# Attention scores from two rounded 32-bit parts on 48 rows, two heads in the two halves of the array

### What is the reference?

```python
q = _heads(x @ Wq + bq)
k = _heads(x @ Wk + bk)
v = _heads(x @ Wv + bv)
att = jnp.einsum('bhqd,bhkd->bhqk', q, k) * scale
att = jnp.where(causal[None, None], att, -jnp.inf)
y = jnp.einsum('bhqk,bhkd->bhqd', jax.nn.softmax(att, axis=-1), v)
...
attc = jnp.einsum('bhqd,bhkd->bhqk', qc, kc) * scale
y = y + jnp.einsum('bhqk,bhkd->bhqd', jax.nn.softmax(attc, axis=-1), vc)
```

### What was edited?

q and k are split into two parts that are rounded to float32r, a 32-bit type that TensorE takes as it is. Three products of parts are stacked, 48 rows, and with two rows for the maximum 50. Heads 0 and 1 of a group lie on partitions 0 to 63, heads 2 and 3 on 64 to 127. The units come in an order in which a score matmul and the unit matmul behind it lie in different halves. The causal mask of a self unit becomes two matmuls on 64 rows each. In the projections ScalarE writes the first part and VectorE the second.

```diff
-NSPLIT = 3
-PAIR_ROWS = 6 * D
+NSPLIT = 2
+LANES = 2
+LANE = P // LANES
+LH = GH // LANES
+PAIR_ROWS = 3 * D
 SHIFT_ROWS = NSPLIT
+DEPTH = PAIR_ROWS + SHIFT_ROWS
...
-Q_STACK = [0, 1, 2, 0, 1, 0]
-K_STACK = [0, 0, 0, 1, 1, 2]
+Q_STACK = [0, 0, 1]
+K_STACK = [0, 1, 0]
...
-        self.q_self, self.k_self = sb("q_self", [P, GH, T], BF16), sb("k_self", [P, GH, T], BF16)
-        self.q_cross, self.k_cross = sb("q_cross", [P, GH, T], BF16), sb("k_cross", [P, GH, TC], BF16)
+        self.q_self, self.k_self = sb("q_self", [P, LH, T], F32), sb("k_self", [P, LH, T], F32)
+        self.q_cross, self.k_cross = sb("q_cross", [P, LH, T], F32), sb("k_cross", [P, LH, TC], F32)
...
-    for r, p in enumerate(parts):
-        sp.dma_start(dst[r * D:(r + 1) * D], rows[n, p]).then_inc(loaded, 16)
+    for lane in range(LANES):
+        for r, p in enumerate(parts):
+            at = lane * LANE + r * D
+            sp.dma_start(dst[at:at + D], rows[n, p][:, lane * LH:(lane + 1) * LH, :]).then_inc(loaded, 16)
+
+def rounded(t):
+    return t.bitcast(F32R)
...
-                    act.activation(proj[:, s % 2, :], ps_split[s % S_PSUM][:, :], ACT.Identity, bias=bias)
-                    act.activation(parts[:, s % PARTS, 0, :], ps_split[s % S_PSUM][:, :], ACT.Identity, bias=bias)\
-                       .then_inc(part1, 1)
-                    if s:
-                        second_part(s - 1)
+                    act.activation(rounded(parts[:, s % PARTS, 0, :]), ps_split[s % S_PSUM][:, :], ACT.Identity,
+                                   bias=bias).then_inc(part1, 1)
...
-                        dve.tensor_tensor(rest[:, s % 2, :], proj[:, s % 2, :], parts[:, s % PARTS, 0, :],
-                                          ALU.subtract).then_inc(rest1, 1)
-                        if s:
-                            third_part(s - 1)
+                        dve.scalar_tensor_tensor(rounded(parts[:, s % PARTS, 1, :]), ps_split[s % S_PSUM][:, :],
+                                                 b_col[job[1]][:, job[2]:job[2] + 1], parts[:, s % PARTS, 0, :],
+                                                 ALU.add, ALU.subtract).then_inc(part2, 1)
...
+LANE_0, LANE_1 = range(LH), range(LH, GH)
+UNIT = []
+for _a, _b in zip(LANE_0, LANE_1):
+    UNIT += [(_b, 0), (_b, 3), (_a, 1), (_a, 2), (_b, 1), (_b, 2), (_a, 0), (_a, 3)]
+for _a, _b in zip(LANE_0, LANE_1):
+    for _t in range(QT):
+        UNIT += [(_b, _t), (_a, _t)]
+
+def lane_rows(head, n):
+    at = head // LH * LANE
+    return slice(at, at + n)
...
-                    pe.matmul(out[:, 0:(t + 1) * P], q, k_self[slot][0:PAIR_ROWS, h, 0:(t + 1) * P],
+                    half = lane_rows(h, LANE)
+                    pe.matmul(out[:, 0:(t + 1) * P], q, rounded(k_self[slot][rows, h % LH, 0:(t + 1) * P]),
                               start=True, stop=False)
-                    pe.matmul(out[:, t * P:(t + 1) * P], ident_h[:, :], mask_q[:, :],
+                    pe.matmul(out[:, t * P:(t + 1) * P], mask_rows[half, LANE:LANE + P], mask_q[half, 0:P],
+                              start=False, stop=False)
+                    pe.matmul(out[:, t * P + LANE:(t + 1) * P], mask_rows[half, 0:P], mask_q[half, 0:LANE],
                               start=False, stop=True).then_inc(unit_ready, 1)
...
                     ins = pe.matmul(ps_max[u % 2][:, c * T:(c + 1) * T], q,
-                                    k_cross[slot][0:PAIR_ROWS, h, c * T:(c + 1) * T], start=True, stop=True)
+                                    rounded(k_cross[slot][rows, h % LH, c * T:(c + 1) * T]), start=True, stop=True)
...
             def scores(n, step, h, slot):
+                rows = lane_rows(h, DEPTH)
...
-                    ins = pe.matmul(out[:, :], k_cross[slot][0:last, h, off:off + P], q_cross[slot][0:last, h, :],
-                                    start=True, stop=True)
+                    ins = pe.matmul(out[:, :], rounded(k_cross[slot][rows, h % LH, off:off + P]),
+                                    rounded(q_cross[slot][rows, h % LH, :]), start=True, stop=True)
...
                     for h in range(GH):
                         scores(n, step, h, slot)
-                        for u in fill[h]:
-                            unit(n + 1, u, 1 - slot)
+                        if nxt and step < KS:
+                            unit(n + 1, units_of_step(step)[h], 1 - slot)
+                        elif nxt:
+                            unit(n + 1, units_of_step(step)[h // 2], 1 - slot, (h % 2,))
...
-    scr = {n: nc.dram_tensor(f"scr_{n}", [B, H, D, NSPLIT, TC if n == "kc" else T], BF16).ap()
+    scr = {n: nc.dram_tensor(f"scr_{n}", [B, H, D, NSPLIT, TC if n == "kc" else T], F32).ap()
```

More of the change, by code:

```diff
@@ L7 @@
 F32 = mybir.dt.float32
+F32R = mybir.dt.float32r
 BF16 = mybir.dt.bfloat16
@@ L98, in sb @@
             return ctx.enter_context(nc.sbuf_tensor(f"{name}{slot}", shape, dt))
-        self.q_self, self.k_self = sb("q_self", [P, GH, T], BF16), sb("k_self", [P, GH, T], BF16)
-        self.q_cross, self.k_cross = sb("q_cross", [P, GH, T], BF16), sb("k_cross", [P, GH, TC], BF16)
+        self.q_self, self.k_self = sb("q_self", [P, LH, T], F32), sb("k_self", [P, LH, T], F32)
+        self.q_cross, self.k_cross = sb("q_cross", [P, LH, T], F32), sb("k_cross", [P, LH, TC], F32)
         self.values = sb("values_in", [P, STEPS, GH * D], F32)
+        self.ones_set = ctx.enter_context(nc.semaphore(f"ones_set{slot}"))
         self.self_loaded = ctx.enter_context(nc.semaphore(f"self_loaded{slot}"))
@@ L105, in __init__, with set_ones @@
         self.values_loaded = ctx.enter_context(nc.semaphore(f"values_loaded{slot}"))
[L107 to L112, removed]
+    def set_ones(self, eng):
+        for t in (self.k_self, self.k_cross):
+            for lane in range(LANES):
+                rows = slice(lane * LANE + LANE // 2, (lane + 1) * LANE)
+                eng.memset(t[rows].rearrange("p j t -> p (j t)"), 1.0).then_inc(self.ones_set, 1)
     def load_self(self, sp, scr, n):
@@ L151, with build_projections @@
 assert NS % S_PSUM == 0 and NS % PARTS == 0 and NV % V_RUN == 0 and NS % 2 == 0 and NV % V_PSUM == 0
-def build_projections(nc, a, scr, first_stacks, ones_set):
+def build_projections(nc, a, scr, first_stacks):
     with ExitStack() as ctx:
@@ L246, in _ @@
                 sp.wait_ge(value_stored[i], 16 * (1 + 1))
+            sp.wait_ge(first_stacks.ones_set, 2 * LANES)
             first_stacks.load_self(sp, scr, 0)
@@ L268, in _ @@
             pool.wait_ge(ident_ready, 2)
-            first_stacks.set_ones(pool, ones_set, 0)
+            first_stacks.set_ones(pool)
         @block.scalar
         def _(act):
-            act.sem_inc(part1, S_PSUM)
             act.sem_inc(xT_copied, 1)
@@ L316, in _ @@
         def _(dve):
-            dve.sem_inc(rest1, 2)
-            dve.sem_inc(part3, 2)
+            dve.sem_inc(part2, S_PSUM)
             dve.sem_inc(value_copied, V_PSUM)
@@ L403, in _ @@
                         _, name, m, blk = job
-                        pe.wait_ge(part1, b * NS + s + 1)
+                        pe.wait_ge(part2, b * NS + s + 1)
                         out = ps_split[s % S_PSUM][:, :]
@@ L453 @@
 BANK_OF[BANK_JOBS[-1]] = 1
+LANE_0, LANE_1 = range(LH), range(LH, GH)
[5 more added lines that the diff above has]
+        UNIT += [(_b, _t), (_a, _t)]
+assert len(UNIT) == UNITS and QT == 4
+def lane_rows(head, n):
+    at = head // LH * LANE
+    return slice(at, at + n)
 def units_of_step(k):
@@ L476, in build_attention @@
         ident = sb("ident_b", [P, P])
-        ident_h = sb("ident_bh", [P, P], BF16)
+        mask_rows = sb("mask_rows", [P, LANE + P], BF16)
         mask_q = sb("mask_q", [P, P], BF16)
         neg_max = [sb(f"neg_max{i}", [P, GH * QT]) for i in range(2)]
-        neg_rest = [sb(f"neg_rest{i}", [P, GH * QT]) for i in range(2)]
-        neg_parts = [sb(f"neg_parts{i}", [P, NSPLIT, GH * QT], BF16) for i in range(2)]
-        shift_rows = [sb(f"shift_rows{i}", [ROWS, P], BF16) for i in range(2)]
+        neg_parts = [sb(f"neg_parts{i}", [P, LANES, NSPLIT, LH * QT]) for i in range(2)]
+        shift_rows = [sb(f"shift_rows{i}", [ROWS, P]) for i in range(2)]
         probs = [sb(f"probs{i}", [P, GH, T]) for i in range(2)]
@@ L494, in rows_bank @@
         def rows_bank(kind):
-            return bank(("rows", kind))[:, :].bitcast(BF16)[0:ROWS, 0:P]
+            return bank(("rows", kind))[0:ROWS, 0:P]
         def max_bank(u):
@@ L526, in _ @@
         def _(sp):
+            sp.wait_ge(stacks[1].ones_set, 2 * LANES)
             stacks[1].load_self(sp, scr, 1)
@@ L551, in _ @@
             pool.memset(ident[:, :], 0.0).then_inc(split_step, 1)
-            pool.memset(ident_h[:, :], 0.0).then_inc(split_step, 1)
+            pool.memset(mask_rows[:, :], 0.0).then_inc(split_step, 1)
             pool.memset(mask_q[:, :], 0.0).then_inc(split_step, 1)
             pool.wait_ge(split_step, 3)
-            for t in (ident, ident_h):
```

(91 more changed lines are left out.)

30 lines of the change are left out of this document (5 added, 25 removed).

### Where does the old version spend its time?

How to read it: one execution, slowest core, us unless ns; L and a number is a source line. 1 busy time by engine, 2 the same in 40 slices (tenths; PEclk the granted TensorE clock), 3 DMA queues, 4 the chain that set the end, 5 groups by cost and what they waited for, 6 DMA issues and landing times. The chain is left out here.

```text
span 1039.4 us, 19557 instructions
## 1 busy us (share of the span) xinstructions
PE 928.4 (89%) x4907; PEld 438.0 (42%) x4908; DVE 639.7 (62%) x1037; ACT 531.7 (51%) x1070; POOL 267.7 (26%) x522
## 2 busy tenths in 40 slices
PE   6999389999999999999999999977647999999994
PEld 4555123333333333333333333216644666666662
DVE  5886587777777787778777877604681323233331
ACT  5775326677777777777777777773201111111110
POOL 2000121221122112211221122204002555545452
PEclk9999659999999999999999999998656999999997
DMA  5778731642555246423552265005200222222221
GB/s 195 260 257 232 257 53 32 133 96 50 101 112 114 52 79 132 101 47 96 112 124 49 71 132 142 1 1 167 102 1 20 42 49 41 45 45 44 47 41 20
DMA packets 71947, 96.07 MB, mean 92 GB/s; under 512 B 10865, under 2 KB 56689, under 8 KB 70897
## 3 DMA queue, kind: packets, MB, share of 16 engines
q1 hardware_dynamic: 63184, 84.85, 31.7%
q0 software_dynamic: 8736, 10.92, 6.6%
HBM read 63.72 MB, written 31.59 MB: 92 GB/s over the span
## 5 line engine op out<-in xcount | busy, mean ns | idle before, releaser
L682 DVE TENSOR_REDUCE neg_max<-ps_max 128x1 f32<-128x1024 f32 (+4 forms) x512 | 416.8, 854 | 104.1 <-PE ps_max L731 68.9
L658 ACT ACTIVATE probs<-ps_bank 128x512 f32<-128x512 f32 (+3 forms) x768 | 382.4, 545 | 168.2 <-PE ps_bank L761 89.4
L777 PE MATMUL ps_sum<-probs,values 128*32 128x512 f32 (+3 forms) x1536 | 184.8, 553 | 2.4 <-ACT probs L658 1.0
L761 PE MATMUL ps_bank<-q_cross,k_cross 99*128 99x512 bf16 x512 | 181.5, 382 | 6.0 <-DMA k_cross<-scr_kc 3.7
L731 PE MATMUL ps_max<-k_cross,q_cross 96*128 96x512 bf16 x512 | 159.5, 394 | 2.3 <-DVE neg_max L682 1.6
L1443 PE MATMUL ps_gate<-w_gate,xT_e 128*128 x312 | 150.3, 605 | 1.1 <-ACT xT_e L1400 1.1
L1403 ACT ACTIVATE gelu<-ps_gate 128x512 f32<-128x512 f32 x39 | 23.3, 597 | 181.9 <-PE ps_gate L1443 181.9
L761 PEld LDWEIGHTS ps_bank<-q_cross,k_cross 99*128 99x128 bf16 x512 | 48.5, 96 | 156.1 <-ACT probs L658 86.5
L1421 DVE TENSOR_SCALAR y_out<-ps_y,slot_weight 128x256 f32<-128x256 f32 x39 | 18.9, 484 | 123.5 <-PE ps_y L1459 123.5
L722 PE MATMUL ps_max<-k_self,q_self 96*128 96x128 bf16 (+3 forms) x256 | 77.0, 313 | 15.7 <-POOL mask_q L559 15.5
L757 PE MATMUL ps_bank<-q_self,k_self 99*128 99x512 bf16 (+3 forms) x256 | 77.2, 311 | 13.1 <-ACT probs L658 6.7
(11 more groups left out here) (199 smaller groups left out, 927.1 us busy)
## 6 DMA issues: line engine op xcount, KB each, us to landing
k_cross<-scr_kc SPq DMA_DIRECT2D x96, 128.0 KB, 4.3
w_gate<-in_gating_w SPq DMA_DIRECT2D x8, 1024.0 KB, 8.4
scr_kc<-parts SPq DMA_DIRECT2D x16, 384.0 KB, 3.2
scr_v<-v_out SPq DMA_DIRECT2D x12, 512.0 KB, 3.6
q_self<-scr_q SPq DMA_DIRECT2D x96, 64.0 KB, 3.4
k_self<-scr_k SPq DMA_DIRECT2D x96, 64.0 KB, 2.5
q_cross<-scr_qc SPq DMA_DIRECT2D x96, 64.0 KB, 2.2
values_in<-scr_v SPq DMA_DIRECT2D x16, 384.0 KB, 5.9
```

Of the source, the lines that this page charges most:

```text
L658: act.activation(probs[step % 2][:, h, off:T], bank(("score", step * GH + h))[:, off:T], ACT.Exp, scale=SCALE)\
L682: dve.tensor_reduce(neg_max[kind][:, h * QT + t:h * QT + t + 1], scores, AX.X, ALU.max, negate=True).then_inc(unit_max, 1)
L761: ins = pe.matmul(out[:, :], k_cross[slot][0:last, h, off:off + P], q_cross[slot][0:last, h, :], start=True, stop=True)
L777: ins = pe.matmul(ps_sum[h * VW:(h + 1) * VW, off:T], values[slot][:, step, h * VW:(h + 1) * VW], probs[step % 2][:, h, off:T], start=firs ...
```

### What were the times without the change?

| | before |
|---|---|
| time, median of 3 | 1044.94 us (1040.2 to 1047.57) |
| span of the profiled execution | 1039.4 us |
| TensorE (PE) matmuls busy | 928.4 us, 89% |
| TensorE weight loads (PEld) busy | 438.0 us |
| VectorE (DVE) busy | 639.7 us, 62% |
| ScalarE (ACT) busy | 531.7 us, 51% |
| GpSimd (POOL) busy | 267.7 us, 26% |
| bytes moved by DMA | 96.07 MB |

### Did it help?

The kernel now needs 1.3% more time.

The changed kernel takes 1058.01 us (median of 4 runs, 1055.7 to 1061.15) against 1045.83 us before on the same chip: 1.0133 times as long, 95% interval 1.0105 to 1.0161. It is slower by 1.3%.

What follows compares the result with a forecast made beforehand. TensorE was taken to set the pace in attention, then VectorE's maxima to bound the cross step at 2.44 us. Attention's 50 us and the projections' 8 us gave 1045 - 58 = 987 us, range 945 to 1070.

Steps and rivals of the forecast that it cites:

- A rounded 32-bit matmul was taken to stream like a bf16 one: Cross-attention step: a rounded 32-bit score matmul takes as long as a bf16 one, 0.22 us; no row showed one.
- the two halves of the rows to work side by side: Cross-attention step: score and maxima matmuls overlap in different halves, so 1.84 us becomes some 0.92 us, 1.9 us for TensorE alone.
- VectorE's two maxima of 1.22 us then bound it at 2.44 us: Cross-attention step: VectorE sets the pace once TensorE's work is halved, saving 0.4 us a step, 3.2 us a group of eight.
- not 50: Attention over 15 groups: 4.2 us a group would be 63 us, counted as 50 us because weight loads eat part.
- The projections were to give 8 us: Projections, 0 to 131 us: fewer ScalarE and VectorE passes per tile, stores grown by a third, counted as 8 us saved.
- The strongest way to the other side: Attention steps: rounded matmul takes some 0.48 us, halves overlap only half, time near 1180 us (full overlap: 1040); slower given 0.28.

### Why was the prediction wrong?

The forecast was 987 us, 58 us less; measured were 1058.0 against 1045.8 us, 1.3% slower. Point by point:

- A rounded 32-bit matmul was taken to stream like a bf16 one, and the two halves of the rows to work side by side. Both held. A score and the matmul for the maxima behind it start together (347.98 us in the trace), and two such pairs take 0.57 us (347.98 to 348.55), where four bf16 matmuls one after the other took 0.87 us. The Trainium skill, page "TensorE: Matmul & The Clock Gate", Part 3, says that matmuls on different tiles of the array run concurrently; the trace agrees for the two halves, by the pair at 347.98 us. That part also says that matmuls are never reordered. Inside a half the traces agree; across the halves they do not: with the order of the units turned round, so that a score and the matmul behind it lie in the same half, two scores started at 441.88 us and then two matmuls for the maxima (442.22 us), where the program has them in turn. A cross step took 2.86 us there in place of 2.67 us, still with part of the overlap.
- **The step that failed: "VectorE's two maxima of 1.22 us then bound it at 2.44 us".** It compared engines one by one and left out a chain that runs through three of them. In a cross step the third score is issued behind a weighing; 0.53 us later its exponential starts; the weighing of that step needs this and the next exponential, 1.14 us; the weighing takes 1.00 us, and behind it the next step's third score is issued: 2.67 us (347.98, 348.51, 349.65, 350.65 us). TensorE's other matmuls for the scores stand in the gaps of this chain. Halving the two exponentials inside it brought the step to 2.47 us and the kernel to 1034.2 us; halving the two others, with as much ScalarE work gone, left the step at 2.67 us. Over the cross steps of a group that is 21.7 and 23.47 us, against 23.48 in the changed kernel. So a plain step gave back 0.17 us (2.84 to 2.67), not 0.4 us, the eight cross steps of a group some 0.8 us, not 3.2, and all groups up to the last 8.2 us, not 50. About 5 us more, an estimate from four groups that took 34.65 to 34.86 us at a granted clock of 0.95 in place of 33.5 us at 1.00, went to the clock. Whether the second exponential or the score that reuses the first one's bank (349.16 us, and 0.49 us to its end) closes the chain was not separated; both go through the first exponential. The trace before showed the floor: in its last group, where no maxima are computed, a step still took 2.56 us.
- **What made it slower than before, and was in no term of the sum: the clock in the last group.** There the scores use 50 rows of the array each, and the matmuls for the maxima that filled the other half are missing. The granted clock fell to 0.60 on average, the weighing took 1.86 us in place of 1.0 us, a step 4.06 us, and the group from copy to copy of the sums 42.4 us where it had been 29.1: 13.4 us. With extra matmuls in the idle half of the last group alone the clock held at 1.00, that group took 30.9 us and the kernel 1046.4 us, level with the kernel before (1.0017, 0.9969 to 1.0065). With no extra matmul but all 128 rows in the last group's scores the clock held too, and that group took 30.5 us, though the kernel still took 1053.4 us: its first group's sums came 5.0 us later and its router took longer, neither explained.
- The router took 3.1 us more. With the extra matmuls in the last group it took 79.1 us, as before the change, with the 128 rows 84.4 us; what sets this was not settled.
- The projections were to give 8 us. The ScalarE and VectorE passes did go (ScalarE 34 us busy in place of 77), but TensorE was busy 99 of 131 us, as before, and the first group's sums came 0.5 us later. A lighter engine that doesn't set the pace paid nothing.
- The strongest way to the other side was a rounded matmul twice as slow. The time did end on that side, to which the forecast gave 0.28, but not for that reason: in each half of the rows these matmuls start 0.23 us apart (from the pair at 348.32 us to the one at 348.55 us).
- Left open: 2.6 us more in the experts and 3.2 us between the attention and the router's first matmul. Most of both is also there in the two kernels that kept the clock in the last group (251.4 and 251.6 us of experts against 249.0 before; 14.5 and 14.8 us between attention and router, where the changed kernel has 15.4 and the one before 12.2), so that clock is not their cause. Between attention and router GpSimd waits 5.56 us for its own sequencer in place of 2.95 us. No run was made on either.

The main cause: the chain score, exponentials, weighing holds a cross step at 2.67 us, so the halved matmul work earned 8 us; and the emptier array lost its clock in the last group, which took 42.4 us in place of 29.1, 13.4 us more.

### What carries over to other kernels?

Before halving the work of the busiest engine, follow one step from an instruction to the same instruction of the next step, through every engine; a stretch of the same loop that lacks the work to be cut, here the last group, shows the floor for free. And count what the engine's clock will do where the work gets thinner: packing two matmuls into one array leaves half of it empty wherever the partner is missing. When moving an instruction in an engine's queue to shorten a chain, look at what the instruction that it now stands behind waits for.

### What did the runs show of the hardware?

- The granted clock of TensorE in the last group went with how the scores filled the array. With the same number of matmuls and columns and the same waits, scores on 50 rows had a clock of 0.60 on average, scores on 128 rows 1.00; the former also overlapped in pairs, the latter did not. The Trainium skill, page "TensorE: Matmul & The Clock Gate", Part 1, ties the clock to how busy TensorE has been; this case agrees in so far as extra matmuls brought the clock back to 1.00. How the chip counts, the runs don't show.
- A float32r matmul of 512 columns on half of the rows followed the one ahead of it in the same half by 0.23 or 0.24 us, or by 0.34 us where that one was the first behind a weighing or a wait; a bf16 one took 0.22 us. A float32r matmul stands once in the trace, while the four plain 32-bit matmuls of a weighing stand there as eight (x8).
- Matmuls in the two halves of the rows did not keep one common order. In the kernel with the order of the units turned round, scores of both halves started at 441.88 us although three matmuls stand between them in the program. Inside each half, and for the weighings on all rows, the order of the program held in the steps looked at.
